# A mixture-of-experts stage in another order: six layer-1 blocks first, the scaling of y behind the second h_lo, two weight pieces behind x_hi

## The chip, the cores and the metric

The kernel runs on one core of a Trainium2 chip. The metric is the device time of one execution in microseconds, as the median of several runs. One execution was also recorded by the hardware profiler; its time, and the span from its first to its last instruction, are given below.

## What is computed

The reference takes x of 2 x 256 channels x 32 x 32, adds an attention block over 1024 positions (1x1 convolutions, softmax, output convolution), and then a mixture of experts over the 2048 tokens of 256 values. Cut to the second half, where the change lies:

```python
gate = softmax(xt @ Wg)                      # 2048 tokens, 8 experts
topv, topi = top_k(gate, 2)
scores = zeros(T, 8).at[rows, topi].set(topv / (topv.sum(-1) + 1e-6))
for e in range(8):
    h = gelu(xt @ W1[e] + b1[e])             # 256 -> 1024, exact gelu
    ye = h @ W2[e] + b2[e]                   # 1024 -> 256
    out = out + ye * scores[:, e:e + 1]
```

## The kernel before

Everything up to the routing (attention, gates, the sorting of tokens by expert) is unchanged and ends at about 163 us of the span. What follows is called the expert stage here. Each token is computed by its two experts alone. The tokens of one expert are gathered in tiles: two blocks of 128 tokens, or three (`WIDE`) in the first tile of an expert with an odd number of blocks. For these inputs there are 17 tiles, two of them wide, called T0 to T16 here in the order in which they run.

All products are made exact by splitting each factor into a high and a low part in the fp32r format and adding three products: `product3` in layer 1 (lines 1277 to 1279), lines 1612 to 1616 in layer 2. So one 128-wide block of the hidden layer (there are `HJ` = 8) costs six matmuls in layer 1 and three per 128 tokens in layer 2.

A tile runs over five engines, each with its own instruction order, tied by counting semaphores:

- **TensorE** (`tile`, `layer1`, `layer2`, `turn_x`): waits for the split x (`x_split`) and the split weights (`w_split`), runs layer 1 of `RING` = 4 blocks, then alternates layer 2 of an old block with layer 1 of a new one, then transposes the next tile's gathered rows (`turn_x`, line 1578), then does the last four layer-2 blocks. Layer 1 of block j writes PSUM bank j % 4, and so waits for the gelu of block j - 4. Layer 2 of block j waits for `h_split`, that is h_lo of block j.
- **ScalarE** (`tile`, lines 811 to 834): for each block a gelu into `h_raw` (line 818, a ring of four) and the same gelu again into `h_hi` (821). In the first tile of each expert but the last it also copies one of eight pieces of the next expert's weights into `w_hi` after each block (831). After the last gelu it copies the transposed x of the next tile to `x_hi` (808), in such a tile ahead of the eighth piece.
- **VectorE** (`tile`, lines 1210 to 1236): `h_lo` = h_raw - h_hi (1216) for each block; behind the first one `y_scaled` of the tile before (1207), which waits for GpSimd's `y_free`; the low parts of the weight pieces, `w_lo` (1225); `x_lo` (1198); and at the tile's end `y_sum`, the result with its bias (1234).
- **GpSimd** (`tile`, lines 554 to 575): once the next tile has been transposed, gathers the rows of the tile after it by three indirect transfers into `xg` (523), then gives `y_free`, waits for the scaled y, and adds it to the output by indirect transfers (573); then the scores are moved.
- **SyncE** (line 396 on): issues the 2 MB weight load of expert e (349, 351) once `w_split` says that all pieces up to those of expert e - 2 are split, which frees that buffer.

The loop over experts is a loop of four over pairs on TensorE. At each expert it reads a word of `bounds` (line 341) into registers, branches over the wide tile (1647), and over the loop of the narrow ones (1649, 1650).

Of the kernel before, what the change touches and what calls it, by code (L numbers as in the profile page):

```python
# [16 lines left out]
F32 = mybir.dt.float32  # L17
# [3 lines left out]
ALU = mybir.AluOpType  # L21
ACT = mybir.ActivationFunctionType
# [11 lines left out]
E, H = 8, 1024  # L34
HJ = H // P
# [8 lines left out]
HALF = NBLK // 2  # L44
ROW = C + E
RING = 4
WCOLS = KC * H + HJ * C
PIECE = WCOLS // HJ
SCALE = float(TC) ** -0.5
# [3 lines left out]
def metaformer_kernel(nc, x_tok_d, q1_d, q2_d, k1_d, k2_d, v_d, o_d, aff_d, og_d, ob_d,  # L53
                      wg_d, w1_d, b1_d, w2_d, b2_d, out_d):
    ctx = ExitStack()
    with ctx:
# [537 lines left out]
        def _(act):  # L594
# [211 lines left out]
            def x_high(n):  # L806
                act.wait_ge(xg_turned, n + 1)
                act.activation(x_hi[:, :, :], banks[:, 6:8, 0:TILE], ACT.Copy
                               ).then_inc(xhi_done, 1)

            def tile(t, e, width, split):
                w = width * P
                for j in range(HJ):
                    act.wait_ge(l1_ready, t * HJ + (j + 1))

                    act.wait_ge(h_split, t * HJ + (j + 1))
                    bias = b1t[:, e * HJ + j:e * HJ + j + 1]
                    act.activation(h_raw[j % RING][:, 0:w], banks[:, j % RING, 0:w], ACT.Gelu, bias=bias)  # L818

                    act.wait_ge(l2_done, t * HJ + (j + 1))  # L820
                    act.activation(h_hi[:, j, 0:w], banks[:, j % RING, 0:w], ACT.Gelu, bias=bias  # L821
                                   ).then_inc(gelu_done, 1)
                    if split and e + 1 < E:
                        if j == 0:
                            act.wait_ge(w_loaded[(e + 1) % 2], 32 * ((e + 1) // 2 + 1))

                            act.wait_ge(l2_done, t * HJ + HJ)
                        c = slice(j * PIECE, (j + 1) * PIECE)
                        if j == HJ - 1:
                            x_high(t + 1)  # L830
                        act.activation(w_hi[(e + 1) % 2][:, c], w_raw[(e + 1) % 2][:, c], ACT.Copy  # L831
                                       ).then_inc(whi_done, 1)
                if not (split and e + 1 < E):
                    x_high(t + 1)


            def first_x_high():
# [25 lines left out]
        def _(dve):  # L863
# [337 lines left out]
            def y_scaled(t, e):  # L1201
# [5 lines left out]
                    ins = dve.tensor_scalar(y_out[:, i, :], y_sum[:, i, :], score[:, i, e:e + 1], None, ALU.mult)  # L1207
                ins.then_inc(y_weighted, 1)

            def tile(t, e, width, split, prior):  # L1210

                w = width * P
                for j in range(HJ):
# [1 line left out]
                    dve.wait_ge(l2_done, t * HJ + (j + 1))  # L1215
                    dve.tensor_tensor(h_lo[:, j, 0:w], h_raw[j % RING][:, 0:w], h_hi[:, j, 0:w].bitcast(F32),  # L1216
                                      ALU.subtract).then_inc(h_split, 1)
                    if j == 0 and prior is not None:
                        y_scaled(t - 1, prior)
                    if split and e + 1 < E:  # L1220
                        c = slice(j * PIECE, (j + 1) * PIECE)
                        if j == HJ - 1:
                            x_low(t + 1)
                        dve.wait_ge(whi_done, HJ * (e + 1) + j + 1)
                        dve.tensor_tensor(w_lo[(e + 1) % 2][:, c], w_raw[(e + 1) % 2][:, c],  # L1225
                                          w_hi[(e + 1) % 2][:, c].bitcast(F32), ALU.subtract).then_inc(w_split, 1)
                if not (split and e + 1 < E):
                    x_low(t + 1)

                dve.wait_ge(l2_done, t * HJ + 2 * HJ)  # L1230

# [42 lines left out]
        def _(pe):  # L1274
# [345 lines left out]
            def tile(t, e, n, width):  # L1620

                pe.wait_ge(x_split, t + 1)
                pe.wait_ge(w_split, HJ * e + HJ // 2)
                for j in range(RING):
                    layer1(t, n, j, width)
                pe.wait_ge(w_split, HJ * e + HJ)
                for j in range(RING, HJ):
                    layer2(t, n, j - RING, width)
                    layer1(t, n, j, width)
                turn_x(t + 1)  # L1630
                for j in range(HJ - RING, HJ):
                    layer2(t, n, j, width)


# [45 lines left out]
```

## Time and profile before

| | us |
|---|---|
| runs shown: 407.31, 407.92, 407.95; median | 407.92 |
| profiled execution | 406.45 |
| its span, first to last instruction | 404.7 |
| busy, share of the span: TensorE / its weight load | 364.6 (90%) / 328.2 (81%) |
| busy: VectorE / ScalarE / GpSimd | 257.7 (64%) / 253.8 (63%) / 185.3 (46%) |

The profiled execution is 1.75 us longer than its span. TensorE is busy for nine tenths of the span, but the matmuls overlap, so its busy share is no measure of how close it is to its peak. The engines other than TensorE have room on the average; whether they have it in a given tile is read from that tile.

### The profile page before, as it was taken

The numbers are of one execution on the slowest core, as the hardware profiler recorded it, in microseconds if no ns is written. First come the engines' busy times: TensorE is split into PE (matmuls) and PEld (weight loads), VectorE is DVE, ScalarE is ACT, GpSimd is POOL, SyncE is SP. The second block draws the span as 40 slices with busy tenths as digits, with TensorE's granted clock in tenths as the row PEclk, the third lists the DMA queues.
The fourth block names the chain that finished last, engine by engine and source line by source line (L and its number), as shares of the span: only waits on it lengthen the run. The fifth ranks groups of instructions, "written<-read, shape, count | busy, mean of one in ns | idle before, by whom it ended". The sixth has DMA issues, their size and how long they took to land.

```text
span 404.7 us, 8276 instructions
## 1 busy us (share of the span) xinstructions
PE 364.6 (90%) x2532; PEld 328.2 (81%) x2533; DVE 257.7 (64%) x650; ACT 253.8 (63%) x555; POOL 185.3 (46%) x232
## 2 busy tenths in 40 slices
PE   5989978999999797999999999899999999999960
PEld 4435456888889686999999999898999999899960
DVE  5858388788667996654477446784467754934530
ACT  2596657669557764756667467785667855865530
POOL 5800000002024754235666656686656656766553
PEclk9999999999999878999999999999999999999995
DMA  8810000000002774628325632668415624242342
GB/s 266 270 39 2 0 1 2 0 2 0 1 3 105 290 268 122 241 72 217 64 46 140 174 53 48 175 129 264 65 42 117 183 44 74 31 68 53 54 60 32
DMA packets 22966, 38.62 MB, mean 95 GB/s; under 512 B 2577, under 2 KB 17297, under 8 KB 22801
## 3 DMA queue, kind: packets, MB, share of 16 engines
q1 hardware_dynamic: 14896, 25.41, 18.4%
q0 software_dynamic: 8032, 12.82, 18.0%
q14 instruction: 28, 0.22, 0.2%
q8 instruction: 10, 0.16, 0.2%
HBM read 28.85 MB, written 9.37 MB: 94 GB/s over the span
## 4 chain that ended last, share of the span: by engine, by line
PE 55%; DVE 13%; issue 10%; POOL 9%; ACT 6%; DMA 3%; POOLq 2%; DVEq 1%; ACTq 0%
PE banks L1277 9%; PE banks L1279 9%; PE banks L1278 9%; PE banks L1612 6%; PE banks L1614 5%; PE banks L1616 5%; POOL xg L523 4%; PE banks L1392 3%; PE banks L1315 3%; POOL out_rows L573 3%; PE banks L1578 2%; DMA xg<-xn_rows,idx_in 2%; ACT prob L675 2%; DVE expx L915 1%; DVE y_out L1207 1%
## 5 line engine op out<-in xcount | busy, mean ns | idle before, releaser
L818 ACT ACTIVATE h_raw<-banks,b1t 128x256 f32<-128x256 f32 (+1 forms) x136 | 68.1, 501 | 77.0 <-PE banks L1279 77.0
L1216 DVE TENSOR_TENSOR h_lo<-h_raw,h_hi 128x256 fp32r<-128x256 f32 (+1 forms) x136 | 58.7, 442 | 68.0 <-ACT h_hi L821 66.9
L573 POOL DMA_INDIRECT out_rows<-y_out,idx_out x36 | 72.4, 2010 | 41.9 <-DVE y_out L1207 36.1
L1277 PE MATMUL banks<-x_hi,w_hi 128*128 128x256 f32 (+1 forms) x272 | 79.6, 293 | 6.4 <-issue 2.7
L1612 PE MATMUL banks<-w_hi,h_hi 128*128 128x256 f32 x288 | 83.3, 289 | 1.3 <-DVE h_lo L1216 1.2
L1614 PE MATMUL banks<-w_lo,h_hi 128*128 128x256 f32 x288 | 81.4, 283 | 0.0
L1616 PE MATMUL banks<-w_hi,h_lo 128*128 128x256 f32 x288 | 81.4, 282 | 0.0
L1279 PE MATMUL banks<-x_hi,w_lo 128*128 128x256 f32 (+1 forms) x272 | 78.6, 289 | 0.0
L1278 PE MATMUL banks<-x_lo,w_hi 128*128 128x256 f32 (+1 forms) x272 | 78.6, 289 | 0.0
L523 POOL DMA_INDIRECT xg<-xn_rows,idx_in x57 | 57.3, 1005 | 27.9 <-POOL idx_in L517 16.3
L821 ACT ACTIVATE h_hi<-banks,b1t 128x256 fp32r<-128x256 f32 (+1 forms) x136 | 68.1, 501 | 0.0
L1277 PEld LDWEIGHTS banks<-x_hi,w_hi 128*128 128x128 f32 x272 | 52.0, 191 | 8.3 <-issue 8.2
L1612 PEld LDWEIGHTS banks<-w_hi,h_hi 128*128 128x128 f32 x288 | 55.0, 191 | 2.1 <-DVE h_lo L1216 1.9
L1614 PEld LDWEIGHTS banks<-w_lo,h_hi 128*128 128x128 f32 x288 | 55.1, 191 | 0.0
L1616 PEld LDWEIGHTS banks<-w_hi,h_lo 128*128 128x128 f32 x288 | 55.0, 191 | 0.0
L1278 PEld LDWEIGHTS banks<-x_lo,w_hi 128*128 128x128 f32 x272 | 52.1, 191 | 0.0
L1279 PEld LDWEIGHTS banks<-x_hi,w_lo 128*128 128x128 f32 x272 | 52.0, 191 | 0.0
L475 POOL TENSOR_SCALAR rstd<-x_square 128x4 f32<-128x4 f32 x4 | 1.0, 248 | 100.4 <-ACT xn L704 100.4
L1225 DVE TENSOR_TENSOR w_lo<-w_raw,w_hi 128x512 fp32r<-128x512 f32 x56 | 38.6, 689 | 1.3
L831 ACT ACTIVATE w_hi<-w_raw 128x512 fp32r<-128x512 f32 x56 | 37.7, 674 | 0.0
L684 ACT ACTIVATE pt_hi<-banks 128x512 fp32r<-128x512 f32 x32 | 17.4, 594 | 15.6 <-PE banks L1392 15.6
L945 DVE TENSOR_REDUCE rmax<-banks 128x1 f32<-128x1024 f32 x16 | 19.5, 1221 | 7.8 <-PE banks L1279 7.8
(219 smaller groups left out, 668.8 us busy)
## 6 DMA issues: line engine op xcount, KB each, us to landing
w_raw<-in_w SPq DMA_DIRECT2D x16, 1024.0 KB, 7.9
xn_rows<-xn SPq DMA_DIRECT2D x2, 1056.0 KB, 4.7
x<-in_x_tok SPq DMA_DIRECT2D x4, 512.0 KB, 5.4
out_rows<-x SPq DMA_DIRECT2D x1, 2048.0 KB, 9.3
b2b<-in_b SPq DMA_DIRECT2D x1, 1024.0 KB, 4.6
xg<-xn_rows,idx_in POOLq DMA_INDIRECT x57, 3.2
out_rows<-y_out,idx_out POOLq DMA_INDIRECT x36, 3.9
out_rows<-x POOLq DMA_DIRECT2D x1, 384.0 KB, 3.2
```

What stands on the lines that cost most here:

```text
L523: pool.indirect_dma_start(xg[:, i, :], None, xs_d, bass.IndirectOffsetOnAxis(ap=idx_in[:, i:i + 1], axis=0)).then_inc(done, 16)
L573: pool.indirect_dma_start(out_d, bass.IndirectOffsetOnAxis(ap=idx_out[:, i:i + 1], axis=0), y_out[:, i, :], None, compute_op=ALU.add).then ...
L818: act.activation(h_raw[j % RING][:, 0:w], banks[:, j % RING, 0:w], ACT.Gelu, bias=bias)
L821: act.activation(h_hi[:, j, 0:w], banks[:, j % RING, 0:w], ACT.Gelu, bias=bias).then_inc(gelu_done, 1)
L1216: dve.tensor_tensor(h_lo[:, j, 0:w], h_raw[j % RING][:, 0:w], h_hi[:, j, 0:w].bitcast(F32), ALU.subtract).then_inc(h_split, 1)
L1225: dve.tensor_tensor(w_lo[(e + 1) % 2][:, c], w_raw[(e + 1) % 2][:, c], w_hi[(e + 1) % 2][:, c].bitcast(F32), ALU.subtract).then_inc(w_spli ...
L1277: pe.matmul(out, a_hi, b_hi, start=start, stop=False)
L1278: pe.matmul(out, a_hi, b_lo, start=False, stop=False)
L1279: return pe.matmul(out, a_lo, b_hi, start=False, stop=stop)
L1612: pe.matmul(out, h_hi[:, j, r], w_hi[e % 2][:, c], start=j == 0 and i < 2, stop=False, skip_group_check=width == WIDE)
L1614: pe.matmul(out, h_hi[:, j, r], w_lo[e % 2][:, c], start=False, stop=False, skip_group_check=width == WIDE)
L1616: ins = pe.matmul(out, h_lo[:, j, r], w_hi[e % 2][:, c], start=False, stop=j == HJ - 1, skip_group_check=width == WIDE)
```

## The change

Three edits in the expert stage, all of order. TensorE runs layer 1 of six blocks (`AHEAD`) before the first layer 2, and then two pairs of a layer 2 and a layer 1; the transposition of the next x stands ahead of layer 2 of block 4 as before, which is now after two more layer-2 blocks. VectorE scales y of the tile before behind the second h_lo, not the first. And in the tiles that split the next expert's weights, the last two of the eight pieces are made, on ScalarE and on VectorE, after the last gelu (h_lo) and after x_hi (x_lo); before, piece 6 stood between the last two gelus, and piece 7 behind x_hi. PSUM banks, rings, buffers and the number of instructions of each kind stay.

```diff
--- before.py
+++ after.py
@@ -44,6 +44,7 @@
 HALF = NBLK // 2
 ROW = C + E
 RING = 4
+AHEAD = 6
 WCOLS = KC * H + HJ * C
 PIECE = WCOLS // HJ
 SCALE = float(TC) ** -0.5
@@ -808,6 +809,10 @@
                 act.activation(x_hi[:, :, :], banks[:, 6:8, 0:TILE], ACT.Copy
                                ).then_inc(xhi_done, 1)
 
+            def next_high(e, j):
+                c = slice(j * PIECE, (j + 1) * PIECE)
+                act.activation(w_hi[e % 2][:, c], w_raw[e % 2][:, c], ACT.Copy).then_inc(whi_done, 1)
+
             def tile(t, e, width, split):
                 w = width * P
                 for j in range(HJ):
@@ -825,13 +830,12 @@
                             act.wait_ge(w_loaded[(e + 1) % 2], 32 * ((e + 1) // 2 + 1))
 
                             act.wait_ge(l2_done, t * HJ + HJ)
-                        c = slice(j * PIECE, (j + 1) * PIECE)
-                        if j == HJ - 1:
-                            x_high(t + 1)
-                        act.activation(w_hi[(e + 1) % 2][:, c], w_raw[(e + 1) % 2][:, c], ACT.Copy
-                                       ).then_inc(whi_done, 1)
-                if not (split and e + 1 < E):
-                    x_high(t + 1)
+                        if j < HJ - 2:
+                            next_high(e + 1, j)
+                x_high(t + 1)
+                if split and e + 1 < E:
+                    next_high(e + 1, HJ - 2)
+                    next_high(e + 1, HJ - 1)
 
 
             def first_x_high():
@@ -1207,6 +1211,12 @@
                     ins = dve.tensor_scalar(y_out[:, i, :], y_sum[:, i, :], score[:, i, e:e + 1], None, ALU.mult)
                 ins.then_inc(y_weighted, 1)
 
+            def next_low(e, j):
+                c = slice(j * PIECE, (j + 1) * PIECE)
+                dve.wait_ge(whi_done, HJ * e + j + 1)
+                dve.tensor_tensor(w_lo[e % 2][:, c], w_raw[e % 2][:, c], w_hi[e % 2][:, c].bitcast(F32),
+                                  ALU.subtract).then_inc(w_split, 1)
+
             def tile(t, e, width, split, prior):
 
                 w = width * P
@@ -1215,17 +1225,14 @@
                     dve.wait_ge(l2_done, t * HJ + (j + 1))
                     dve.tensor_tensor(h_lo[:, j, 0:w], h_raw[j % RING][:, 0:w], h_hi[:, j, 0:w].bitcast(F32),
                                       ALU.subtract).then_inc(h_split, 1)
-                    if j == 0 and prior is not None:
+                    if j == 1 and prior is not None:
                         y_scaled(t - 1, prior)
-                    if split and e + 1 < E:
-                        c = slice(j * PIECE, (j + 1) * PIECE)
-                        if j == HJ - 1:
-                            x_low(t + 1)
-                        dve.wait_ge(whi_done, HJ * (e + 1) + j + 1)
-                        dve.tensor_tensor(w_lo[(e + 1) % 2][:, c], w_raw[(e + 1) % 2][:, c],
-                                          w_hi[(e + 1) % 2][:, c].bitcast(F32), ALU.subtract).then_inc(w_split, 1)
-                if not (split and e + 1 < E):
-                    x_low(t + 1)
+                    if split and e + 1 < E and j < HJ - 2:
+                        next_low(e + 1, j)
+                x_low(t + 1)
+                if split and e + 1 < E:
+                    next_low(e + 1, HJ - 2)
+                    next_low(e + 1, HJ - 1)
 
                 dve.wait_ge(l2_done, t * HJ + 2 * HJ)
 
@@ -1621,14 +1628,15 @@
 
                 pe.wait_ge(x_split, t + 1)
                 pe.wait_ge(w_split, HJ * e + HJ // 2)
-                for j in range(RING):
+                for j in range(AHEAD):
                     layer1(t, n, j, width)
                 pe.wait_ge(w_split, HJ * e + HJ)
-                for j in range(RING, HJ):
-                    layer2(t, n, j - RING, width)
+                for j in range(AHEAD, HJ):
+                    layer2(t, n, j - AHEAD, width)
                     layer1(t, n, j, width)
-                turn_x(t + 1)
-                for j in range(HJ - RING, HJ):
+                for j in range(HJ - AHEAD, HJ):
+                    if j == HJ - RING:
+                        turn_x(t + 1)
                     layer2(t, n, j, width)
```

## Rows read from the trace of the kernel before

**Rows 1.** Windows: expert stage; us, busy (x) of PE, PEld, DVE, ACT, POOL, clock, DMA, GB/s.

```profile
162.60:390.60 228.00, 221.35 (x1782) 218.41 (x1782) 134.36 (x291) 150.41 (x345) 137.72 (x152) 1.00 0.45 104
```

**Rows 2.** Waits of TensorE from 150 us on: releaser, total us, times, longest.

```profile
PE banks L1277 <- issue: 2.7, 5, 0.7
PE banks L1277 <- DVE w_lo L1225: 2.0, 2, 1.0
...
PE banks L1612 <- DVE h_lo L1216: 1.2, 2, 0.9
...
PE banks L1578 <- DMA xg<-xn_rows,idx_in: 0.6, 1, 0.6
```

**Rows 3.** Timeline of TensorE in T8 and T4: start, us, instruction, [idle before].

```profile
274.78 0.28 PE L1279 MATMUL banks<-x_hi,w_lo 128*128 128x256 f32 x1
276.00 0.39 PE L1612 MATMUL banks<-w_hi,h_hi 128*128 128x256 f32 x1 [0.94 <-DVE h_lo L1216]
...
227.95 0.88 PE L1578 MATMUL banks<-ident,xg 128*128 128x128 f32 x6 [0.55 <-DMA xg<-xn_rows,idx_in]
...
280.41 0.82 PE L1578 MATMUL banks<-ident,xg 128*128 128x128 f32 x6
```

**Rows 4.** Timeline of VectorE in T8, at the scaling of y.

```profile
274.73 0.88 DVE L1207 TENSOR_SCALAR y_out<-y_sum,score 128x256 f32<-128x256 f32 x3 [1.84 <-POOLq L568]
```

**Rows 5.** Timeline of ScalarE at the end of T3, a tile that splits weights.

```profile
214.59 0.72 ACT L831 ACTIVATE w_hi<-w_raw 128x512 fp32r<-128x512 f32 x1
215.11 0.57 ACT L818 ACTIVATE h_raw<-banks,b1t 128x256 f32<-128x256 f32 x1
...
215.82 0.92 ACT L808 ACTIVATE x_hi<-banks 128x768 fp32r<-128x768 f32 x1
```

**Rows 6.** Timeline of VectorE: x_lo of T3, last h_lo of T9.

```profile
216.77 0.96 DVE L1198 TENSOR_TENSOR x_lo<-banks,x_hi 128x768 fp32r<-128x768 f32 x1 [0.27 <-ACT x_hi L808]
...
293.64 0.45 DVE L1216 TENSOR_TENSOR h_lo<-h_raw,h_hi 128x256 fp32r<-128x256 f32 x1 [1.02 <-ACT h_hi L821]
```

**Rows 7.** Timeline of TensorE: the first matmul of T4, T7 and T10.

```profile
217.96 0.38 PE L1277 MATMUL banks<-x_hi,w_hi 128*128 128x256 f32 x1
...
257.98 0.38 PE L1277 MATMUL banks<-x_hi,w_hi 128*128 128x256 f32 x1 [1.03 <-DVE w_lo L1225]
...
296.91 0.38 PE L1277 MATMUL banks<-x_hi,w_hi 128*128 128x256 f32 x1 [0.65 <-issue]
```

**Rows 8.** TensorE's sequencer, by line: duration ns, first and last start us.

```profile
L1650 PEldq ALU_OP  x1: 32/32/32, 255.6 to 255.6; - x1
...
L1650 PEldq ALU_OP  x1: 32/32/32, 294.2 to 294.2; - x1
...
L1604 PEldq ALU_OP  x1: 32/32/32, 284.8 to 284.8; - x1
```

**Rows 9.** Timeline of TensorE's weight loads in layer 1 of T9.

```profile
284.77 0.19 PEld L1279 LDWEIGHTS banks<-x_hi,w_lo 128*128 128x128 f32 x1
...
286.57 0.19 PEld L1279 LDWEIGHTS banks<-x_hi,w_lo 128*128 128x128 f32 x1
```

**Rows 10.** Timeline of GpSimd: the gather's start in T3 and in T16.

```profile
216.28 0.26 POOL L517 COPY idx_in<-row_in 128x3 uint32 x1 [0.18 <-POOL score_next L532]
...
388.12 0.19 POOL L517 COPY idx_in<-row_in 128x3 uint32 x1 [0.94 <-PE banks L1578]
```

**Rows 11.** Timeline of SyncE: weight loads after T3, T6 and T7.

```profile
218.36 0.37 SPq L349 DMA_DIRECT2D w_raw<-in_w  x1
...
257.44 0.37 SPq L349 DMA_DIRECT2D w_raw<-in_w  x1
...
270.89 0.37 SPq L349 DMA_DIRECT2D w_raw<-in_w  x1
```

**Rows 12.** DMA queues at 219 to 220 and 221 to 222: packets, MB, share.

```profile
q0 software_dynamic: 44, 0.13, 59.6%
...
q1 hardware_dynamic: 100, 0.41, 103.2%
```

## The prediction

> **What bounds the kernel now.** I read the windows first. In the expert stage TensorE is busy 221.35 of 228.0 us, at a granted clock of 1.00 (2.4 GHz), VectorE 134, ScalarE 150, GpSimd 138 [rows 1]. A change of order that leaves the matmuls as they are can only win back TensorE's own gaps, so the list of its waits is the next view [rows 2]: 2.7 us of "issue" in five places, 2.0 put down to w_lo in two, 1.2 to h_lo in two, 0.6 to a gather. To see where they lie I went through TensorE's timeline tile by tile. Of the 17 tiles expert 0 has T0 to T2, 1 has T3 to T5, 2 has T6, 3 has T7 to T9, 4 has T10, 5 has T11 and T12, 6 has T13, 7 has T14 to T16; T0 and T11 are 384 wide. The first tile of experts 0 to 6 also splits the next expert's weights; I call these seven "split tiles", the rest "plain".
>
> A stall costs more than its idle column says, since matmuls overlap: the second layer-2 block of T8 starts 1.22 us after the matmul before it, where 0.12 is the rule, and its first matmul lasts 0.39 in place of 0.28. That is 1.1 + 0.1 = 1.2 us lost for a shown wait of 0.94 [rows 3]. All losses below are counted so, as shown idle plus 0.16 plus 0.1.
>
> **Part 1: y scaled behind the second h_lo.** In T8 VectorE stands 1.84 us in front of y_out, which waits for GpSimd's y_free; the second h_lo is queued behind it and starts about 0.8 us after y_out's start at 274.73 [rows 4], and TensorE's second layer-2 block waits for that. With h_lo(1) ahead of the wait, the next to be late is h_lo(2), wanted two 0.72 us blocks later in the old order, and in the new one only after 10 blocks, 7.2 us into the tile; y_out ended about 5 us into T8. So these stalls go: T8 1.2, T4 0.29 + 0.26 = 0.55, and four too small for the waits list (T2, T7, T13, T14), 0.7 together. **2.45 us.**
>
> The price: y_out is later by up to one h_lo. In a plain tile it waits for y_free anyway. In a split tile one round of ScalarE (two gelus, one weight piece) is 215.82 - 214.59 = 1.23 us [rows 5], so GpSimd's adds, and the gather queued behind them, start up to 1.2 us later. I come back to this.
>
> **Part 2: the last two weight pieces behind the last gelu and x_hi.** Piece 6 now stands between gelu 6 and gelu 7: 0.52 us from its start to the gelu's [rows 5]. ScalarE runs through a split tile without a gap, so gelu 7, x_hi, h_lo(7) and x_lo come 0.5 us earlier; the two pieces end when they did, after x_lo, and VectorE's last w_lo too (the same work in another order), so y_sum behind it and the next weight load, which waits for that w_lo, keep their places. x_lo ends at 217.73, T4 starts at 217.96 [rows 6, 7], 0.26 + 0.1 late; T7 to T8 in the same way 0.2. **0.55 us** gone.
>
> The larger piece is at the change of expert, and it is not w_lo, although the list says so: the first layer 1 of an expert needs only pieces that were split long before. In T9 h_lo(7) ends at 294.09 [rows 6]; TensorE's sequencer leaves the tile's loop at 294.2 [rows 8], loads the bounds, branches, and the first matmul of T10 starts at 296.91 [rows 7]. So 2.8 us of control work begins when the last layer-2 block may be issued. T6 is the same: out of the loop at 255.6, T7 at 257.98. Half a microsecond off h_lo(7) comes off the gap as it stands: T6 to T7 and T13 to T14 (1.28 and 1.25 lost) 0.53 each, T10 to T11 (0.37 + 0.26 lost) 0.6. **1.65 us.** Without a loop row for T13, I take its boundary as T6's.
>
> **Part 3: six layer-1 blocks first.** No matmul is added, and the turn of x stays behind eight layer-1 and four layer-2 blocks. Layer 1 of block 7 ends two blocks, 1.44 us, earlier, and in plain tiles h_lo(7) with it. But the sequencer can't use that: when it reached T9's first layer-2 block (284.8 [rows 8]), the last of the 24 layer-1 pairs issued began 15 pairs after the one then loading (284.77 to 286.57, 0.12 each [rows 9]). It runs some 15 to 16 pairs, 1.9 us, ahead of the array. In T9 it left the loop 1.7 us ahead. So 0.1 to 0.2 us is to be had at each of the four plain boundaries: **0.5 us** of their 3.3. (The Trainium skill, "Advanced Engine Details and Errata", section Engine Queue Depths, gives TensorE 64 entries. With two entries to a pair that is 32 pairs, and by it all 3.3 us would go; the row shows half that depth.) New waits: layer 1 of blocks 4 and 5 needs gelus 0 and 1, 2.9 and 3.6 us into the tile; with 0.72 us for the first block and rounds of 1.23 [rows 5] ScalarE has them through at about 1.9 and 3.2 even in split tiles. I cost them at nothing.
>
> **Gross:** 2.45 + 0.55 + 1.65 + 0.5 = 5.15 us.
>
> **What takes it back.** After four split tiles a weight load is issued that shares the DMA engines with the gather for the tile after next. In T3 GpSimd's gather starts at 216.28 [rows 10], the load at 218.36 [rows 11]; one gather of three got through at once (0.13 MB at 219), then the queue of the load had the engines to itself (221: 103%, no packet of a gather) [rows 12], and the turn of x in T4 waited until 227.95 [rows 3], 9.6 us after the load's issue. (The skill's "DMA: Bandwidth & Descriptors", section Queues, rings and completion order, has each engine go round between queues packet by packet; by it the gathers would land sooner and cost nothing. The trace shows them shut out for two microseconds.) So T4's turn is tied to the load, not to TensorE: what is won from T3's end to there (0.36 + 0.55 = 0.9) is lost in the wait. And with the gather up to 1.2 us later its first third falls behind the load too: between 0 and 1.0 us more (0.13 MB in that one window of 219); I take 0.4. For T8, load at 270.89 [rows 11] plus 9.6 is 280.5, and its turn stood at 280.41 [rows 3]: of 0.2 + 0.2 + 1.2 won since T7 I leave 0.25. T7 (257.44 + 9.6 = 267.0, its turn at 266.9 without a wait) must have landed earlier than that bound; I charge it nothing. Together **2.6 us back**. T11 is wide and T13 issues no load. In the plain tiles at the end GpSimd waits 0.94 us for each turn of x [rows 10], which covers the y_out that comes up to 0.5 later, so the tail keeps its length.
>
> **Net:** 5.15 - 2.6 = 2.55. The profiled execution took 406.45 (span 404.7, 1.75 around it) and would take 403.9; the median of the runs shown is 407.92, 1.5 above it, and becomes **405.4 us**. About 0.2%, 0.8 us, is what a measurement of this kernel can tell from no change.
>
> **Rivals.**
> - *Gathers keep pace* (packets alternate, or GpSimd is not late after all): nothing or little is given back, 407.9 - 5.1 = 402.8. For it: T7's gather landed without a wait. Against: T4. Chance 0.13.
> - *The sequencer runs further ahead than 16 pairs*, so that h_lo(7) alone holds it: the four plain boundaries give up the other 2.8 us: 402.6. Against it: the one row of a full queue. 0.05.
> - *The change of expert is not begun by h_lo(7)*, but by the fetch of the branch target: 1.65 and 0.5 fall away, 407.5; or the gathers cost about 1 us more at T4 and at T8. Either is no change, 407.5 to 408. 0.15.
> - *Slower:* the late gathers get no packet until the load has ended. If I put that end at the present turns of T4 and T8, the three need 3 us more at 0.13 MB a microsecond: T4 3 later, T8 3 later less the 0.55 won at T7's start, 5.45 in all, against 2.2 won elsewhere (T2, T13, T14, T10 and the plain boundaries): 3.2 slower, 411.1. It decides from about 1.4 us behind the present turns. Against it: gathers do move in the load's second half. 0.1.
> - The forecast, 404.2 to 406.8: 0.57.
>
> Range: from the two fast rivals' side 403.2, on the other the no-change case whole, 407.7; outside are the slower rival and about half the fast ones. Faster 0.75 (the forecast and both fast rivals), same 0.15, slower 0.1.
>
> **What would show it.** Right: no TensorE wait on h_lo; T7's and T14's first matmul 0.5 us nearer to the end of the tile before; T10 to T11 without a gap; plain boundaries almost as long as now; waits on xg in T4 and T8 of 1.5 to 2.5 and 0.5 to 1.2 us. Wrong: plain boundaries that vanish (deep queue); xg waits above 3 us; a TensorE wait on gelus in blocks 4 and 5; GpSimd late in T16, seen in y_out's wait before the end.

## The result, and the profile after

The changed kernel took 405.82 us in the median of 22 runs, the kernel before 407.94 in 22 runs beside it. The ratio of their times is 0.9952, with a 95% interval of 0.993 to 0.9974, so it is 0.26 to 0.7% faster. The ratios here and below are not the quotients of the medians, which are of all runs: they leave out the runs that were slow for their kernel (two of the 22 here, 410.75 and 463.61, one in g_y_plain, three in l_free_first). The profiled execution took 406.48 with a span of 404.7.

That span is the one of before to a tenth, so I don't compare spans. The expert stage began at 164.39 in the one execution and at 162.63 in the other, behind a part that the change leaves alone. I compare the stage, from its first layer-1 matmul to 0.12 us, the pace of the matmuls, behind the start of its last one of layer 2: 227.94 us before and 226.13 after, 1.81 less.

The list of TensorE's waits from 150 us on, after (releaser, total us, times, longest):

```profile
PE banks L1585 <- DMA xg<-xn_rows,idx_in: 2.5, 2, 1.8
PE banks L1284 <- issue: 1.7, 4, 0.6
PE banks L1594 <- DMA xg<-xn_rows,idx_in: 1.2, 2, 0.9
PE banks L1284 <- DVE w_lo L1217: 1.0, 2, 0.5
PE banks L1284 <- DVE x_lo L1258: 1.0, 1, 1.0
PE banks L1619 <- DVE h_lo L1226: 0.8, 1, 0.8
```

The third line (`first_turn`) and the fifth lie ahead of the stage. Against [rows 2], "issue" has gone from 2.7 to 1.7 and w_lo from 2.0 to 1.0: these are the changes of expert. The h_lo wait has become one of 0.8, and the wait for gathered rows (now L1585) has grown from 0.6 to 2.5. The same in TensorE's timeline, the turns of T4 and T8, the third layer-2 block of T8, and the first matmuls of T7 and T10:

```profile
229.66 0.87 PE L1585 MATMUL banks<-ident,xg 128*128 128x128 f32 x6 [1.78 <-DMA xg<-xn_rows,idx_in]
...
258.92 0.38 PE L1284 MATMUL banks<-x_hi,w_hi 128*128 128x256 f32 x1 [0.50 <-DVE w_lo L1217]
...
279.32 0.39 PE L1619 MATMUL banks<-w_hi,h_hi 128*128 128x256 f32 x1 [0.80 <-DVE h_lo L1226]
...
281.77 0.87 PE L1585 MATMUL banks<-ident,xg 128*128 128x128 f32 x6 [0.76 <-DMA xg<-xn_rows,idx_in]
...
298.14 0.38 PE L1284 MATMUL banks<-x_hi,w_hi 128*128 128x256 f32 x1 [0.46 <-issue]
```

The idle time ahead of T7 was 1.03 and is 0.50 [rows 7]; the turn of T8 did not wait before [rows 3]. How T8 came to wait twice is in the timelines of VectorE and GpSimd, after:

```profile
263.20 0.88 DVE L1211 TENSOR_SCALAR y_out<-y_sum,score 128x256 f32<-128x256 f32 x3 [0.64 <-POOLq L569]
...
278.05 0.88 DVE L1211 TENSOR_SCALAR y_out<-y_sum,score 128x256 f32<-128x256 f32 x3 [3.86 <-POOLq L569]
278.85 1.81 DVE L1226 TENSOR_TENSOR h_lo<-h_raw,h_hi 128x256 fp32r<-128x256 f32 x5
```

```profile
264.94 5.34 POOL L574 DMA_INDIRECT out_rows<-y_out,idx_out  x1 [1.91 <-DVE y_out L1211]
...
270.58 1.59 POOL L574 DMA_INDIRECT out_rows<-y_out,idx_out  x1 [0.30 <-issue]
...
274.10 1.03 POOL L524 DMA_INDIRECT xg<-xn_rows,idx_in  x1 [0.87 <-POOL idx_in L518]
```

The transfers from y_out to out_rows, one per 128 tokens, are called sums here. In T7 the first sum took 5.34 us; in the kernel before the same sum took 4.07, from 262.33:

```profile
262.33 4.07 POOL L573 DMA_INDIRECT out_rows<-y_out,idx_out  x1 [1.91 <-DVE y_out L1207]
```

With it everything behind it on GpSimd came late: the first gather of T8 2.94 us into the tile (0.29 before), y_free behind the gathers, y_out with a wait of 3.86 in place of 1.84 [rows 4], and the third h_lo, which TensorE wanted, behind that.

Tile lengths, from one tile's first layer-1 matmul to the next tile's, worked out from TensorE's timelines of each kernel's profiled execution. The last row is T1 to T16 together; T0, which differs with the granted clock at the stage's start, is left out. The kernels are those of the experiments, by their first letters. Each column is a single execution. Those of the changed kernel that its ratio goes by took 404.29 to 409.39, and c_no_y's profiled one took 402.87 where its median is 406.17, so a difference of a microsecond between two columns need not hold in the mean.

| | before | after | a | b | c | d | e | g | i | j | k | l | m | n |
|---|---|---|---|---|---|---|---|---|---|---|---|---|---|---|
| T2 | 12.98 | 12.58 | 12.99 | 12.54 | 12.57 | 12.56 | 12.73 | 12.57 | 12.54 | 12.54 | 12.57 | 12.56 | 12.53 | 12.56 |
| T4 | 13.57 | 14.16 | 14.69 | 13.60 | 13.72 | 13.40 | 14.01 | 15.76 | 13.64 | 13.57 | 17.89 | 15.79 | 18.10 | 17.89 |
| T6 | 13.45 | 12.92 | 12.93 | 13.46 | 12.94 | 12.88 | 13.61 | 12.88 | 12.88 | 12.93 | 12.89 | 12.90 | 12.94 | 12.90 |
| T7 | 12.51 | 12.24 | 13.05 | 12.52 | 12.24 | 12.80 | 12.52 | 12.25 | 12.91 | 12.34 | 12.71 | 13.07 | 16.54 | 13.82 |
| T8 | 13.44 | 14.19 | 15.35 | 12.97 | 13.47 | 14.01 | 13.46 | 14.21 | 13.87 | 14.99 | 17.58 | 14.16 | 12.66 | 18.02 |
| T10 | 12.77 | 12.30 | 12.31 | 12.80 | 12.30 | 12.29 | 12.75 | 12.30 | 12.27 | 12.32 | 12.30 | 12.27 | 12.29 | 12.32 |
| T13 | 13.58 | 12.91 | 12.88 | 13.58 | 12.91 | 12.92 | 13.60 | 12.91 | 12.93 | 12.92 | 12.91 | 12.97 | 12.89 | 12.92 |
| sum | 210.25 | 208.45 | 212.66 | 208.75 | 207.14 | 208.09 | 210.55 | 210.11 | 208.27 | 208.58 | 215.99 | 210.92 | 215.15 | 217.46 |

The rows of T6, T10 and T13 lie near one of two values in all fourteen kernels. T4, T7 and T8, the tiles at whose start a weight load is issued and whose turn can wait for gathered rows, are where they part.

### The profile page after: what moved, and what is told of

It reads as the page before. It is cut to its first block, busy times and chain, and to the rows that moved or that the text cites. A ratio compares the mean times of both kernels' runs of the same rounds, so it can differ in the third digit from the quotient of the medians.

```text
span 404.7 us, 8276 instructions
## 1 busy us (share of the span) xinstructions
PE 366.6 (91%) x2532; PEld 331.7 (82%) x2533; DVE 256.3 (63%) x650; ACT 252.3 (62%) x555; POOL 183.7 (45%) x232
## 4 chain that ended last, share of the span: by engine, by line
PE 62%; DVE 12%; issue 8%; POOL 6%; ACT 4%; DMA 4%; POOLq 2%; DVEq 1%; ACTq 0%
PE banks L1284 10%; PE banks L1286 10%; PE banks L1285 10%; PE banks L1621 6%; PE banks L1623 6%; PE banks L1619 6%; PE banks L1399 4%; DMA xg<-xn_rows,idx_in 3%; PE banks L1322 3%; PE banks L1585 2%; POOL xg L524 2%; POOL out_rows L574 2%; ACT prob L676 1%; DVE expx L919 1%; DMA out_rows<-y_out,idx_out 1%
## 5 line engine op out<-in xcount | busy, mean ns | idle before, releaser
L823 ACT ACTIVATE h_raw<-banks,b1t 128x256 f32<-128x256 f32 (+1 forms) x136 | 69.3, 509 | 58.7 <-PE banks L1286 55.0
L524 POOL DMA_INDIRECT xg<-xn_rows,idx_in x57 | 58.5, 1026 | 27.9 <-POOL idx_in L518 16.3
L826 ACT ACTIVATE h_hi<-banks,b1t 128x256 fp32r<-128x256 f32 (+1 forms) x136 | 69.5, 511 | 0.0
L814 ACT ACTIVATE w_hi<-w_raw 128x512 fp32r<-128x512 f32 x56 | 36.6, 678 | 0.0
L1202 DVE TENSOR_TENSOR x_lo<-banks,x_hi 128x768 fp32r<-128x768 f32 x17 | 16.3, 957 | 23.7 <-ACT x_hi L809 23.7
```

What stands on the lines that cost most here:

```text
L524: pool.indirect_dma_start(xg[:, i, :], None, xs_d, bass.IndirectOffsetOnAxis(ap=idx_in[:, i:i + 1], axis=0)).then_inc(done, 16)
```

## The experiments

**a_pieces: part 2 alone.** The last two weight pieces behind the last gelu and x_hi, on ScalarE and VectorE; four blocks ahead and y behind the first h_lo, as before.

```
-                        if j == HJ - 1:
-                            x_high(t + 1)
-                        act.activation(w_hi[(e + 1) % 2][:, c], ...
+                        if j < HJ - 2:
+                            next_high(e + 1, j)
+                x_high(t + 1)
+                if split and e + 1 < E:
+                    next_high(e + 1, HJ - 2)
+                    next_high(e + 1, HJ - 1)
...                          (x_low, next_low on VectorE in the same way)
```

> The kernel before with part 2 alone (pieces 6 and 7 behind the last gelu and x_hi). My theory, that the last h_lo of a tile starts the control work of a change of expert: the tiles T6, T10 and T13, counted from their first matmul to that of the next tile, shrink from 13.45, 12.77 and 13.58 us to about 12.9, 12.3 and 13.05; T3 goes from 12.50 to 12.25, which T4's wait for its gather takes back; the plain boundaries T2, T5, T9, T12 stay at 12.9 to 13.0. Together 1.5 us faster. The rival, that the fetch of the branch target sets it: T6, T10 and T13 unchanged, within 0.3 us of before in all.

Measured: 409.71 us, ratio 1.0036 (1.0005 to 1.0066). The boundaries came off to a few hundredths (T6 12.93, T10 12.31, T13 12.88), and more than all of it came back as waits for the second h_lo in T4, T7, T8 and T14 (4.8 us together) and a longer one for gathered rows in T4 (1.33). So the 1.5 us that I expected from it did not come. In T7 the first sum took 5.94 us, y_out of T8 waited 3.83 for GpSimd, and TensorE stood:

```profile
279.92 0.39 PE L1619 MATMUL banks<-w_hi,h_hi 128*128 128x256 f32 x1 [2.92 <-DVE h_lo L1226]
```

So part 2 does at the change of expert what its working says, and in the old order of blocks its tiles pay for it.

**b_ahead: part 3 alone.** Six blocks ahead, nothing else.

```
-                for j in range(RING):
+                for j in range(AHEAD):
                     layer1(t, n, j, width)
...
-                turn_x(t + 1)
-                for j in range(HJ - RING, HJ):
+                for j in range(HJ - AHEAD, HJ):
+                    if j == HJ - RING:
+                        turn_x(t + 1)
```

> The kernel before with part 3 alone (six layer-1 blocks first; y scaled behind the first h_lo, pieces in the old order). Theory: the second layer-2 block comes 1.44 us later in the tile, so its wait for h_lo(1) in T4 and T8 (0.55 and 1.2 us) goes without moving y; plain boundaries gain 0.1 to 0.2 each since the sequencer's queue is full; T6, T10 and T13 stay at about 13.4, 12.8, 13.4; T4's turn of x stays 9.6 us behind the load. 1.2 to 1.6 us faster. The rival, that only moving y removes those stalls: T4 and T8 keep waits on h_lo, under 0.8 us faster. The rival of a deeper queue: plain boundaries fall to 12.3.

Measured: 406.44, ratio 0.9968 (0.9936 to 1.0001), an interval that just takes in no change; in the profile T1 to T16 is 1.5 shorter. The plain boundaries gave 0.2 each (T5 12.79, T9 12.77), T6 and T13 nothing. No wait for h_lo is left, though y stands where it did: with six blocks ahead the second h_lo is wanted two blocks, 1.44 us, later, and that alone covers it. The turns of T4 and T8 waited 1.13 and 0.48 for gathered rows.

**c_no_y: parts 2 and 3, y behind the first h_lo.**

```
-                    if j == 1 and prior is not None:
+                    if j == 0 and prior is not None:
                         y_scaled(t - 1, prior)
```

> The changed kernel with y scaled behind the first h_lo again (parts 2 and 3 without 1). Theory: GpSimd is no longer late, so T4's turn of x is back at about 9.6 us behind the load and T4 at 13.5 (14.16 with the change), T8 loses its wait on h_lo(2) and takes 12.6 to 13.0 (14.19); the h_lo(1) stalls don't come back, since layer 2 starts later. 1.5 us faster than the changed kernel, about 3.3 faster than before. The rival, that part 1 is needed: waits on h_lo of 0.5 to 1.2 us in T4 and T8 again, no faster than the changed kernel.

Measured: 406.17, ratio 0.9953 (0.992 to 0.9985), the same as the whole change; in the profile T1 to T16 is 1.3 shorter than after (T4 13.72, T8 13.47), which the ratios do not bear out. T8 was to be 12.6 to 13.0; it waited 0.34 for h_lo and 0.49 for gathered rows. So the y move gives nothing here beside the other two.

**d_w2first: the changed kernel, the second half of each load (W2) issued first.** It tries whether W1's longer rows shut the gathers out.

```
-            sp.dma_start(raw[:, 0:KC * H]...  w1_d[e]...
             sp.dma_start(raw[:, KC * H:]...   w2_d[e]...
+            sp.dma_start(raw[:, 0:KC * H]...  w1_d[e]...
```

> The changed kernel with the two halves of each weight load in the other order: W2 (rows of 1 KB) before W1 (rows of 4 KB). Theory, that the gathers are shut out while the W1 half passes and get a share while the W2 half does: the gathers land in the first half, T4's wait for xg falls from 1.8 us to below 0.4 and T8's 0.76 to nothing; T8's wait on h_lo(2) stays, since GpSimd is as late as before. 2 to 2.5 us faster than the changed kernel. The rival, that the load goes first whatever its rows: both waits as long as now, or longer.

Measured: 406.14, ratio 0.9964 (0.9938 to 0.9989), T1 to T16 208.09. From 220 to 224 the gathers got no packet again, now beside W2. It is the DMA issued first that passes alone, whichever half it is. The turns of T4 and T8 waited 1.03 and 1.09 (1.78 and 0.76 in the changed kernel).

**e_y: part 1 alone.** The kernel before with `j == 1` in place of `j == 0`.

> The kernel before with part 1 alone: y scaled behind the second h_lo, nothing else. Theory (the y move frees the vector engine for the second h_lo, but the gathers and sums that wait for y start later on the software queue engine): the stall that the second h_lo causes in T8 (13.44 before) and in T4 shrinks, while the wait of the next turn for its gathered rows grows in the split tiles; T4 13.6 to 14.2, T8 13.0 to 14.2, and without six blocks ahead and without the split pieces the boundaries T6, T10, T13 stay at 13.4, 12.8, 13.6. The tiles T1 to T16 together take 208.5 to 210.5 (210.25 before), so the time lies 0 to 1.5 below before. Rival (y alone is worth the 2.45 of the forecast and costs GpSimd nothing that shows): T4 13.0, T8 12.5, T1 to T16 208.0 or less, the time 2.2 or more below before.

Measured: 408.07, ratio 1.0012 (0.9982 to 1.0041): no change, and T1 to T16 at 210.55, 0.3 above before and 0.05 above the upper end expected. The waits list of e_y says where the stall went; no line names h_lo:

```profile
PE banks L1277 <- issue: 2.7, 5, 0.7
PE banks L1578 <- DMA xg<-xn_rows,idx_in: 2.4, 2, 1.4
PE banks L1277 <- DVE w_lo L1225: 2.4, 2, 1.2
```

The 1.2 of h_lo in [rows 2] are gone, and the gathered rows have gone from 0.6 to 2.4, in T4 and T8. T8 is as long as before to 0.02.

**g_y_plain: the changed kernel, y behind the first h_lo in the split tiles only.**

```
-                    if j == 1 and prior is not None:
+                    if j == (0 if split and e + 1 < E else 1) and prior is not None:
```

> The changed kernel with y behind the first h_lo again in the split tiles (those that have a following load of weights or a wide tile), and behind the second h_lo in the plain ones. Theory (in the split tiles the late y makes GpSimd late, and that is what T8 pays): T8 13.0 to 13.5 in place of 14.19, T4 13.5 to 13.7 in place of 14.16, the others as in the changed kernel; T1 to T16 207.1 or less, 1.3 to 1.8 below the changed kernel. Rival (GpSimd is late for another reason, such as longer adds, whatever y does in the split tiles): T8 14.0 to 14.2 and T4 14.1 again, T1 to T16 208.3 to 208.6, the time that of the changed kernel within 0.3.

Measured: 408.83, ratio 0.9989 (0.9953 to 1.0025). The rival came: T8 14.21, with the first sum of T7 at 5.94 us. T4 came out worse than either said, 15.76: its turn waited 1.88, and behind it the granted clock fell. The windows of g_y_plain (us, busy (x) of PE, PEld, DVE, ACT, POOL, clock, DMA, GB/s), and one of after, whose turn waited 1.78:

```profile
230.00:232.00 2.00, 2.00 (x14) 2.00 (x13) 0.69 (x1) 0.82 (x1) 0.61 (x3) 0.67 0.60 66
232.00:234.00 2.00, 2.00 (x12) 2.00 (x11) 0.27 (x1) 0.00 (x0) 1.70 (x2) 0.50 0.20 61
234.00:236.00 2.00, 2.00 (x18) 2.00 (x18) 0.76 (x2) 0.46 (x2) 1.17 (x3) 0.97 0.34 63
```

```profile
232.00:234.00 2.00, 2.00 (x19) 2.00 (x19) 0.92 (x3) 0.00 (x0) 1.70 (x2) 1.00 0.21 53
```

At 0.50 (1.2 GHz) 12 matmuls went where 19 do. From the turn's start to the tile's end T4 took 5.08 us, and 3.59 in the changed kernel: that is 1.49 of the 1.60 us by which it is longer.

**i_load8: the changed kernel, each load in 8 DMAs of 256 KB.**

```
-            sp.dma_start(raw[:, 0:KC * H]...  w1_d[e]...)              # 1 MB
+            for k in range(KC):
+                for h in range(2):
+                    c = slice(k * H + h * (H // 2), k * H + (h + 1) * (H // 2))
+                    sp.dma_start(raw[:, c], w1_d[e, k * P:(k + 1) * P, ...
...                          (W2 in four in the same way; thresholds 32 -> 128)
```

> The changed kernel with each expert's load of weights issued as 8 DMAs of 256 KB in place of 2 of 1 MB. In the changed kernel no packet of the gathers lands for some 3 us while the first DMA of a load passes, whichever half of the weights it is; they share from the second DMA on. Theory (the gathers are let in where one DMA ends and the next begins): gathers get their first packets within 1 us of the load's issue, the turn's waits for gathered rows in T4 (1.78) and T8 (0.76) fall below 0.5, T1 to T16 206.0 to 207.2 in place of 208.45. Rival (the load's queue goes first for some microseconds however it is cut, since the gathers are issued after it and their descriptors come later): gathers get no packet for 2 to 3 us again, waits unchanged within 0.4, T1 to T16 208.2 to 208.8; eight issues on the queue cost SyncE some tenths but nothing on the path.

Measured: 406.24, ratio 0.9958 (0.993 to 0.9986), T1 to T16 208.27. The rival came, but for T4's wait, which fell by 0.51 where it allowed 0.4. The first packets of the gathers came 2.7 us behind the load's issue, at 221.3; in the changed kernel 4.8 us behind it, at 224.6. The DMA queues (packets, MB, share) of i_load8 from 221 to 222, and of the changed kernel from 222 to 223 and from 224 to 225:

```profile
q1 hardware_dynamic: 102, 0.18, 70.2%
q0 software_dynamic: 14, 0.06, 27.2%
```

```profile
q1 hardware_dynamic: 101, 0.41, 102.3%
...
q1 hardware_dynamic: 303, 0.33, 92.3%
q0 software_dynamic: 9, 0.04, 9.5%
```

But the turn of T4 still came 9.34 us behind the load's issue (9.85 in the changed kernel) and waited 1.27, and that of T8 9.93 (9.83). The early packets are of no use where the last one comes no sooner.

**j_no_y_load8: c_no_y with the load in 8 DMAs.**

```
c_no_y's  if j == 0 and prior is not None:   and  i_load8's load
```

> Six blocks ahead and the split pieces without the y move (that kernel took 207.14 for T1 to T16), and each load of weights in 8 DMAs of 256 KB. Theory (the gathers are let in between DMAs): the waits for gathered rows of T4 (1.34) and T8 (0.49) fall below 0.4, T1 to T16 205.7 to 206.3, some 1 to 1.4 below that kernel and about 4 below before. Rival (the cut of the load changes nothing for the gathers): T1 to T16 207.0 to 207.3.

Measured: 404.7, ratio 0.9917 (0.9884 to 0.9949), the lowest of all; its interval overlaps those of the changed kernel and of c_no_y, so it beats the kernel before, and is not shown to beat the other two. The profiled execution speaks against the theory: T8 14.99, with 1.71 for h_lo behind a first sum of 5.94 us, and 0.63 for the gathered rows; T4 waited 1.19.

**k_late_load: the changed kernel, the load held until GpSimd has issued the tile's gathers.**

```
                gather(t + 2)
+                if first:
+                    pool.sem_inc(gathers_sent, 1)
...
+                else:
+                    sp.wait_ge(gathers_sent, e - 2)
                 load_expert(sp, e)
```

> The changed kernel with each load of weights from the fourth expert on issued only after GpSimd has issued the gathers of the tile in which the load's buffer comes free (one semaphore, no wait on PE's path; the load then has some 30 us until its first piece is split). In all kernels so far the turn that waits in T4 and T8 comes 9.2 to 10.0 us after the load's issue, however the load is cut; alone, the gathers of a tile land some 6 us after the first one's issue. Theory (the turn waits because the load takes the queues ahead of the gathers): T4 12.2 to 12.8 in place of 14.16, T8 13.3 to 13.7 in place of 14.19, where the wait for the third h_lo (0.80) stays; T1 to T16 206.0 to 206.9 in place of 208.45, the time 1.5 to 2.4 below the changed kernel. Rival (the gathers are late by GpSimd's own lateness, whatever the load does): T4 13.8 or more, T8 14.0 or more, T1 to T16 208.0 to 208.6.

Measured: 413.36, ratio 1.0109 (1.0053 to 1.0165). Both missed, on the far side: T4 17.89 and T8 17.58. GpSimd's semaphore did not wait for the gathers that stand ahead of it in its program. The load went out 0.80 us behind the first gather's start and ahead of the second; gathers of GpSimd, then the load on SyncE's queue, then the turn:

```profile
219.78 1.19 POOL L527 DMA_INDIRECT xg<-xn_rows,idx_in  x1 [0.86 <-POOL idx_in L521]
221.27 1.23 POOL L527 DMA_INDIRECT xg<-xn_rows,idx_in  x1 [0.31 <-issue]
```

```profile
220.58 0.37 SPq L351 DMA_DIRECT2D w_raw<-in_w  x1
```

```profile
230.96 1.54 PE L1590 MATMUL banks<-ident,xg 128*128 128x128 f32 x6 [2.83 <-DMA xg<-xn_rows,idx_in]
```

So the load came 0.52 later in the tile (1.24 us into T4, 0.72 in the changed kernel), and the turn later with it, 10.4 us behind the load. A wait of 2.83 is followed by some six microseconds at the lower clock:

```profile
232.00:234.00 2.00, 2.00 (x11) 2.00 (x10) 0.61 (x1) 0.81 (x1) 0.39 (x2) 0.50 0.05 7
234.00:236.00 2.00, 2.00 (x11) 2.00 (x11) 0.34 (x1) 0.00 (x0) 1.70 (x2) 0.50 0.21 53
```

A load held until the gathers have landed was not tried.

**l_free_first: the changed kernel, y_out released ahead of the next gathers.**

```
+                pool.wait_ge(y_added, block * 16 + 16)
+                pool.tensor_copy(idx_out[:, :], row_out[:, bass.ds(t, 1), :]...
+                pool.wait_ge(idx_out_set, t + 1)
+                pool.sem_inc(y_free, 1)
                 pool.wait_ge(xg_turned, t + 2)
                 gather(t + 2)
-                pool.wait_ge(y_added, block * 16 + 16)
...
```

> The changed kernel with GpSimd releasing y_out (the wait for the landed sums, the copy of idx_out, y_free) ahead of the next tile's gathers in place of behind them. Theory (VectorE stands at y_out for up to 3.9 us because the release is queued behind three gathers, and what it then catches up without a gap lengthens the next sum): y_out of T8 waits under 1.5 in place of 3.86, the wait for the third h_lo in T8 (0.80) goes, T7's first sum takes 3.1 to 4.1 in place of 5.34; the first gather is issued up to 0.6 later, so the waits for gathered rows stay or grow by that: T4 14.1 to 14.7, T8 13.0 to 13.7; T1 to T16 207.8 to 208.6. Rival (the length of the sums has nothing to do with VectorE's catching up): the first sum in T7 stays above 5, T8 at 14 or more.

Measured: 408.9, ratio 0.9974 (0.9931 to 1.0016): no change that the interval shows. T1 to T16, 210.92, lies above what either side expected. The release did its part: y_out waits for nothing in T8, no wait for h_lo is left in the stage, and the first sum of T7 takes 1.90:

```profile
266.11 1.90 POOL L574 DMA_INDIRECT out_rows<-y_out,idx_out  x1 [0.31 <-issue]
```

The gathers, now behind the landed sums, are what all waits are for: 1.91 in T4 with the fall of the clock (T4 15.79), 0.59 in T7, 1.78 in T8. T8 is 14.16, as long as in the changed kernel, with one wait in place of two.

**m_both and n_c_both: l_free_first and k_late_load together, with y behind the second and behind the first h_lo.**

```
m_both:   the changed kernel + gathers_sent + y_free ahead of the gathers
n_c_both: the same, and  if j == 0 and prior is not None:
```

> The changed kernel with the load behind the gathers and the release of y_out ahead of them. Theory (the two waits that are left in T4 and T8 are the gathers behind the load and the third h_lo behind y_out): T4 12.2 to 12.9, T8 12.2 to 13.0, T1 to T16 205.2 to 206.2, the time 2.3 to 3.2 below the changed kernel and 4 to 5 below before. Rival (with one wait gone another takes its place within T4 and T8): T4 or T8 at 13.4 or more, T1 to T16 207 or more.

> The same two moves without the y move: y scaled behind the first h_lo. Theory (with y_out released early, y costs VectorE its own 0.88 ahead of the second h_lo and no wait): T4 and T8 12.2 to 13.2, T1 to T16 205.3 to 206.6, within 0.5 of the kernel with y behind the second h_lo. Rival (the y move pays once the gathers and the release are out of the way): T8 and T4 together 1 us or more longer than in that kernel.

Measured: 416.66, ratio 1.02 (1.0144 to 1.0255), and 414.7, ratio 1.0124 (1.0062 to 1.0185). The load is late in the tile (1.85 us into T4, 2.59 into T7 in m_both; 2.45 and 1.79 in n_c_both), the turns follow it, and but for T7 of n_c_both the clock falls behind them. T4 of m_both shows the tie by itself: its gathers begin where those of l_free_first do (1.03, 2.36 and 3.65 us into the tile), the load goes out at 1.85 in place of 0.74, and the turn comes at 11.94 in place of 10.71. Load and turn of T4 in l_free_first, then in m_both:

```profile
219.66 0.37 SPq L350 DMA_DIRECT2D w_raw<-in_w  x1
229.63 0.88 PE L1585 MATMUL banks<-ident,xg 128*128 128x128 f32 x6 [1.91 <-DMA xg<-xn_rows,idx_in]
```

```profile
221.23 0.37 SPq L351 DMA_DIRECT2D w_raw<-in_w  x1
231.32 1.54 PE L1590 MATMUL banks<-ident,xg 128*128 128x128 f32 x6 [3.14 <-DMA xg<-xn_rows,idx_in]
```

Only T8 of m_both, whose load went out 0.5 us ahead of the tile, has no more than 0.27 of waiting, and there the tile is 12.66 long.

## Why the prediction was right

**The sum.** I expected 2.55 off the stage and 405.4; the profile shows 1.81, the ratio 1.96 (0.0048 of 407.94), the median 405.82. That is the likeliest case, in its middle, by a balance whose parts did not all come as reckoned. That the stalls which I gave to y went all the same, by another part, is luck. The close agreement is in part luck too: executions of one kernel lie microseconds apart, and the stage is known from one of each.

**The change of expert (1.65).** Right: T6 -0.53, T13 -0.67, T10 -0.47, together 1.67. a_pieces has them alone, e_y and b_ahead don't, so the rival by which they fall away is out. Part 2 brings x_lo forward by the same 0.52 as the last h_lo, so the tile lengths alone don't tell these two apart. The sequencer does. It leaves T6's loop 10.6 us into the tile, at 256.6, just behind the last h_lo (10.52) and ahead of x_lo's end (11.76); in the kernel before it left at 11.1 us [rows 8], with the last h_lo at 11.05 and x_lo at 12.28. After:

```profile
L1658 PEldq ALU_OP  x1: 32/32/32, 256.6 to 256.6; - x1
```

**x_lo (0.55).** T3 is 0.23 shorter and T7 0.27, 0.50 together.

**The plain boundaries (0.5 of 3.3).** T5 -0.25, T9 -0.19 and T12 -0.04, in b_ahead -0.21, -0.21 and -0.18; what T2's boundary gave is part of its -0.40. This fits a sequencer that runs some 16 pairs ahead, which no run varied. By an estimate from the 64 entries that the Trainium skill gives TensorE ("Advanced Engine Details and Errata", Engine Queue Depths), at two to a pair, the boundaries would have vanished; T5, 12.75 against 12.17 for a tile without a boundary, did not.

**y behind the second h_lo (2.45).** The stalls that I counted are gone where I named them (T2, T14 -0.10, T4 and the second block of T8), but I gave them to the wrong part. b_ahead removes them with y in its old place, and e_y, which removes them by y alone, is no faster. The 1.44 us that six blocks ahead give the second h_lo I had used for h_lo(2) and h_lo(7) and not for the one that was stalling. Beside the other two parts the y move is worth nothing that these runs show (c_no_y 0.9953, all three 0.9952).

**What is taken back (2.6): the term that was mis-sized, at T8.** For T3 and T4 together I left 0.4 lost, measured 0.36. For T7 and T8 I left 0.25 won, measured 0.48 lost: 0.73, which is what the stage's sum is short (2.55 - 1.81). The step that failed is the price of "up to 1.2 us later", which I took once. In T6 it holds: the first sum began 5.28 us into the tile, where it had begun at 4.04. But T7 splits weights too, and there the lateness grew. T6 itself was 0.53 shorter, y_out of T7 began 4.28 us into the tile and not 2.62, the first sum began 1.67 later with it, and it took 5.34 in place of 4.07. GpSimd's first gather in T8 then came 2.65 later in the tile, and y_out of T8 began 6.9 us into it where I had it end at 5. So the third h_lo was late after all (1.06 lost of the 1.2 counted as won), against the first sign that I had named for being right, and the gathers ran 2.2 us behind the load.

**Why the sum of T7 grew.** Not by the order of y alone: g_y_plain has y behind the first h_lo there and a sum of 5.94, c_no_y with the same order 4.07. Its length goes with how long VectorE runs without a gap. In the kernel before, the instructions of VectorE follow one another until 265.28, 7.30 us into T7, and the sum ends 1.12 later; after, they do until 268.77, 9.85 into it, and the sum ends 1.51 later. Before, then after, VectorE on both sides of the gap:

```profile
264.86 0.42 DVE L1216 TENSOR_TENSOR h_lo<-h_raw,h_hi 128x256 fp32r<-128x256 f32 x1
265.38 0.69 DVE L1225 TENSOR_TENSOR w_lo<-w_raw,w_hi 128x512 fp32r<-128x512 f32 x1
```

```profile
268.35 0.42 DVE L1226 TENSOR_TENSOR h_lo<-h_raw,h_hi 128x256 fp32r<-128x256 f32 x1
269.02 0.43 DVE L1226 TENSOR_TENSOR h_lo<-h_raw,h_hi 128x256 fp32r<-128x256 f32 x1 [0.25 <-ACT h_hi L826]
```

In the eleven kernels that give y_free behind the gathers, the first sum of T3, T6, T7, T10 and T13 ends 1.1 to 1.5 us behind VectorE's first gap in all 55 cases. A gap comes when VectorE has caught up with ScalarE, and it catches up slowly: a round of h_lo and w_lo takes it 0.94 us in g_y_plain, ScalarE 1.23 [rows 5]. y_out of T7 began at 2.61 in c_no_y and, kept by y_free, at 3.29 in g_y_plain; the gap moved from 7.29 to 9.79 and the end of the sum with it, from 8.41 to 10.96. So a delay of 0.7 us ahead of y_out became one of 2.5 behind it. In l_free_first, m_both and n_c_both eight of the 15 such sums end sooner than that, T7's in l_free_first after 1.90, so what ties a sum to the gap is not shown.

**T4's turn is tied to the load.** Right, and more firmly than I had it. In T4 of all fourteen kernels the turn comes 9.1 to 10.4 us behind the load's issue, whether the first gather was issued 1.1 us ahead of the load or 0.3 behind, whichever half comes first, in 2 DMAs or in 8. It is no fixed bound for other tiles: T7's turn, in the six kernels where it waited, came 7.9 to 9.4 behind. T4's load after:

```profile
219.81 0.37 SPq L350 DMA_DIRECT2D w_raw<-in_w  x1
```

The load kept its place, as I had said, to 0.09 us (12.90 us behind T3's start before, 12.99 after); but T4 starts 0.23 sooner, and so the load lies 0.72 into it and not 0.40. That is 0.32 of the turn's 0.58, and the rest is the turn's 9.85 behind the load in place of 9.59. The rival by which the gathers get nothing until the load has ended is out: from 224 on both queues have packets in the changed kernel. The Trainium skill has each DMA engine go round between the queues packet by packet ("DMA: Bandwidth & Descriptors", Queues, rings and completion order). The start of a load does not show that, as far as the gathers had packets ready by then: the first gather of T4, issued at 220.11, has its first packet at 224.6, where one issued at 231.83, with no load under way, has it at 233.3. Later the packets do mix.

**What stays open.** Why a gather that was issued a microsecond ahead of the load ends no sooner for it; why a sum should wait for a gap of VectorE, and why eight did not; how much of the differences in T4, T7 and T8 holds beyond the one execution of each kernel; and how fast the kernel is with the load clear of the gathers.

## What to carry to other kernels

Where a change has several parts, ask of each stall which part alone would remove it: a stall that a deeper run-ahead covers must not be counted again for the edit aimed at it. Where an engine catches up only a little in each round, a small delay ahead of its run becomes a large one for what waits for the run's end. When a transfer shares the queues with a large load, find which issue its end follows, and try to move that one. Holding a load back by a semaphore that an engine raises behind its transfers in program order did not put the load behind these transfers.

## What the runs showed of the hardware

- Where a load was issued ahead of a tile's gathers, these got no packet while its first 1 MB passed, whichever half that was: until 224.6 in the changed kernel (load issued at 219.81), until 224.3 with W2 first (219.29). From 222 to 224 the load of the changed kernel had the DMA engines to itself (0.41 MB in each microsecond). Cut in 8, it lets the gathers in 2.7 us behind its issue, and T4's turn still comes 9.3 behind it. Where no load is under way, the packets of a tile's gathers in the changed kernel end some 6 us behind the first one's issue at 231.83.
- The granted clock fell to 0.50 behind the waits of 1.88 and 1.91 in T4 (g_y_plain, l_free_first) and stayed at 1.00 behind one of 1.78 in T4 (after) and one of 2.92 in T8 (a_pieces). The length of the wait alone does not decide it. It cost 1.5 us behind the first two, and some 2.7 of T4's 17.89 in k_late_load.
- An indirect sum takes 1.6 us where VectorE stands (the first one of T12). In the 256-wide split tiles it shows 2.2 to 5.9 in the kernels that give y_free behind the gathers, and ends 1.1 to 1.5 us behind the first gap of VectorE; in l_free_first it shows 1.6 and 1.9 in T3 and T7, with no such gap ahead of its end or only just. What makes the difference is not settled, and spans on GpSimd are rough.
- A semaphore that GpSimd raises behind three gathers in its program released SyncE 0.80 us behind the first gather's start, ahead of the second (k_late_load, T4), and 0.82 behind it in T7 and T8.
